# A 16-head attention stage with its small-bank uses and GpSimd's masks in another order

**Trace summary.** How to read it: one execution, slowest core, us unless ns; L and a number is a source line. 1 busy time by engine, 2 the same in 40 slices (tenths; PEclk the granted TensorE clock), 3 DMA queues, 4 the chain that set the end, 5 groups by cost and what they waited for, 6 DMA issues and landing times.

```text
span 2747.6 us, 58757 instructions
## 1 busy us (share of the span) xinstructions
PE 2374.9 (86%) x24102; PEld 1589.2 (58%) x24102; DVE 1697.9 (62%) x3980; ACT 1138.3 (41%) x1655; POOL 917.1 (33%) x1092
## 2 busy tenths in 40 slices
PE   5766899898699769999999999999977884897999
PEld 4633667677455445555555555555544663555776
DVE  3785444443587658888888878888655456663111
ACT  3034233232133316666666656666534240334333
POOL 0245222322477425444444444444221003320000
PEclk8589899998799859999999999999988886998999
DMA  3034213222110000000000000000000001000000
GB/s 127 1 108 170 76 48 92 60 60 67 31 36 29 8 1 2 5 5 2 5 2 5 2 5 5 2 5 2 2 1 1 1 1 62 2 2 1 1 8 9
DMA packets 71527, 71.91 MB, mean 26 GB/s; under 512 B 51040, under 2 KB 64480, under 8 KB 68832
## 3 DMA queue, kind: packets, MB, share of 16 engines
q1 hardware_dynamic: 68944, 66.36, 7.4%
q10 hardware_dynamic: 2320, 1.79, 0.2%
HBM read 43.90 MB, written 24.25 MB: 25 GB/s over the span
## 4 chain that ended last, share of the span: by engine, by line
PE 48%; DVE 13%; issue 2%; ACT 1%; POOL 1%; DMA 1%; POOLq 0%; SPq 0%; DVEq 0%; PEldq 0%; another core or an unknown queue 0%; ACTq 0%
PE turned L418 8%; PE values L433 7%; DVE negM L715 6%; PE pair L412 5%; PE pair L1636 4%; PE turned L1618 4%; PE misc L485 3%; PE misc L514 1%; PE turned L588 1%; DVE negM L786 1%; PE misc L466 1%; PE misc L522 1%; PE turned L1536 1%; DVE acc L761 1%; PE turned L1348 1%
## 5 line engine op out<-in xcount | busy, mean ns | idle before, releaser
L688 ACT ACTIVATE PX<-turned 128x1024 f32<-128x1024 f32 (+1 forms) x640 | 615.5, 1001 | 569.3 <-PE turned L418 340.7
L715 DVE TENSOR_REDUCE negM<-pair 128x2 bf16<-128x512 f32 x1024 | 668.8, 693 | 168.3 <-PE pair L412 154.3
L418 PE MATMUL turned<-qs,qk 32*128 32x256 f32 x4096 | 352.3, 402 | 21.1 <-ACT PX L688 15.3
L412 PE MATMUL pair<-kf_bf,qk_bf 32*128 32x256 bf16 x2048 | 324.1, 273 | 13.1 <-DVE negM L715 5.5
L418 PEld LDWEIGHTS turned<-qs,qk 32*128 32x128 f32 x4096 | 248.4, 185 | 77.8 <-issue 65.6
L433 PE MATMUL values<-PX,values_of_heads 128*32 128x256 f32 x4096 | 274.9, 386 | 0.2 <-ACT PX L688 0.2
L906 POOL TENSOR_SCALAR qs<-mix,keep 128x256 f32<-128x256 f32 x160 | 149.1, 941 | 341.5 <-PE turned L418 314.7
L925 POOL TENSOR_TENSOR qk_bf<-mix,head_mask 128x1024 bf16<-128x1024 f32 x80 | 154.2, 1928 | 198.8 <-ACT mix L697 131.6
L412 PEld LDWEIGHTS pair<-kf_bf,qk_bf 32*128 32x128 bf16 x2048 | 132.3, 93 | 142.4 <-DVE negM L715 113.1
L908 POOL TENSOR_SCALAR qk<-mix,head_mask,setup_sum 128x256 f32<-128x256 f32 x320 | 173.4, 555 | 0.0
L433 PEld LDWEIGHTS values<-PX,values_of_heads 128*32 128x32 f32 x4096 | 107.0, 109 | 94.1 <-issue 43.3
(11 more groups left out here) (472 smaller groups left out, 4372.4 us busy)
## 6 DMA issues: line engine op xcount, KB each, us to landing
values_of_heads<-relay_on SPq DMA_DIRECT2D x16, 576.0 KB, 4.4
relay_mixed<-mix SPq DMA_DIRECT2D x8, 640.0 KB, 3.0
PX<-relay_mixed SPq DMA_DIRECT2D x8, 640.0 KB, 4.3
relay_on<-late SPq DMA_DIRECT2D x4, 1152.0 KB, 5.2
relay_on<-mix SPq DMA_DIRECT2D x4, 1152.0 KB, 5.2
relay_v<-V64s SPq DMA_DIRECT2D x4, 1040.0 KB, 5.5
relay_v<-late SPq DMA_DIRECT2D x4, 1040.0 KB, 5.5
V64s<-relay_v SPq DMA_DIRECT2D x4, 1040.0 KB, 7.3
```

The source lines that it names most:

```text
L412: mm = pe.matmul(PAIR[:, r % 2, t * S:(t + 1) * S], qm_bf[v % 2][strip(r), ORDER[k], t * P:(t + 1) * P], kf_bf[v % 2][strip(r), :], start= ...
L418: mm = pe.matmul(bank[r][:, t * S:(t + 1) * S], km[u % 2][strip(r), ORDER[k], t * P:(t + 1) * P], qs[u % 2][strip(r), k // 2, :], start=t ...
L688: act.activation(PX[:, slot:slot + 2, 0:cols], ST[half][:, :, 0:cols], ACT.Exp, scale=8 ** -0.5).then_inc(done["ex_exped"], 1)
L715: dve.tensor_reduce(negM[:, k // 2, :, 32 * r + SHIFT_ROW[ORDER[k]]], PAIR[:, r % 2, :].rearrange("p (t s) -> p t s", t=NT), X_AXIS, ALU.m ...
```

**Old kernel.**

| what | value |
|---|---|
| time, median of 3 runs | 2731.24 us (2719.75 to 2747.33) |
| the profiled execution's own time | 2749.38 us |
| its span | 2747.6 us |
| mean granted TensorE clock | 0.909 |
| TensorE products busy | 86% of the span |
| VectorE, ScalarE, GpSimd busy | 62%, 41%, 33% |

**Reference program.**

```python
q = jnp.einsum('btc,hdc->bhtd', x, Wq)
k = jnp.einsum('btc,hdc->bhtd', x, Wk)
...
v = jnp.einsum('bthe,bted->bhtd', mix_v, proj_v)
scores = jnp.einsum('bhid,bhjd->bhij', q * scale, k)
probs = jax.nn.softmax(scores, axis=-1)
attn = jnp.einsum('bhij,bhjd->bihd', probs, v)
gate_o = jnp.einsum('btc,hec->bthe', x, Wd)
_, sel_o = jax.lax.top_k(gate_o, K)
mask_o = jax.nn.one_hot(sel_o, E, dtype=x.dtype).sum(axis=3)
res = jnp.einsum('bthe,bthd,efd->bthf', mask_o, attn, Wo)
```

**Patch.** On TensorE the second half of the value product goes ahead of the transposes, the first pair of scores and the first turned scores go ahead of the output projection and the mask products, and the query projection goes behind the second pair and the second turned scores. The wait for the shift row moves from the head of the turned scores to just before the products that read it. ScalarE's copies and GpSimd's masks follow the new order.

```diff
@@ heads_pe, turned(j)
                 if j == 0:
-                    pe.wait_ge(done["ex_shift_ready"], s + 1)
                     pe.wait_ge(done["cr_k_ready"], s + 1)
                 for t in range(NT):
                     for i in range(2):
                         rows = slice(64 * i, 64 * i + 64)
                         pe.matmul(bank[2 * j + i][:, t * S:(t + 1) * S], qk64[s % 3][rows, 2 + t, j * P:(j + 1) * P], qk64[s % 3][rows, j, :], start=t == 0, stop=False)
+                if j == 0:
+                    pe.wait_ge(done["ex_shift_ready"], s + 1)
...
+            if ep:
+                values(2 * s - 1)
             if own:
                 pe.wait_ge(done["ex_max_taken"], 4 * s + 4)
                 pe.wait_ge(done["cr_k_ready"], min(s + 2, 4 * B))
                 for t in range(NT):
                     mm = pe.transpose(MISC[:, :].bitcast(BF16)[:, t * P:(t + 1) * P], negM[:, 0, t, :], ident_bf[:, :])
                 mm.then_inc(done["ex_max_turned"], 1)
-            if ep:
-                values(2 * s - 1)
+            if nx:
+                score_pair(0)
+            if own:
+                turned(0)
             if s >= 12 and s % 4 == 0:
...
                 mm.then_inc(done["l0f_g"], 1)
             if nx:
-                score_pair(0)
+                score_pair(1)
             if own:
-                turned(0)
+                turned(1)
             if n2:
...
                 mm.then_inc(done["ex_q_projected"], 1)
-            if nx:
-                score_pair(1)
             if own:
-                turned(1)
                 values(2 * s)
@@ heads_act
+            if own:
+                exps(2 * s)
             if 0 <= g < 4 * B:
                 act.wait_ge(done["l0f_g"], g + 1)
...
             if own:
-                exps(2 * s)
+                exps(2 * s + 1)
             if n2:
                 act.wait_ge(done["ex_q_projected"], s + 3)
...
-            if own:
-                exps(2 * s + 1)
@@ heads_pool
                 pool.tensor_tensor(qk64_bf[v % 2][:, 0:2, :], qk64[v % 3][:, 0:2, :], one, ALU.mult)
-                pool.wait_ge(done["cr_k_ready"], v + 1)
-                pool.tensor_tensor(qk64_bf[v % 2][:, 2:4, :], qk64[v % 3][:, 2:4, :], one, ALU.mult).then_inc(done["ex_bf_ready"], 1)
...
                 ins.then_inc(done["l0f_maskblocks"], 1)
+            if n2:
+                pool.wait_ge(done["cr_k_ready"], v + 1)
+                pool.tensor_tensor(qk64_bf[v % 2][:, 2:4, :], qk64[v % 3][:, 2:4, :], one, ALU.mult).then_inc(done["ex_bf_ready"], 1)
```

More of the change, by code:

```diff
@@ L1117, in heads_pool @@
         def heads_pool(pool, s):
-            if 0 <= s + 2 < 4 * B:
-                v = s + 2
-                one = c("ones")[:, 0:1].unsqueeze(2).broadcast_to([P, 2, S])
+            n2, g = 0 <= s + 2 < 4 * B, s - 7
+            v = s + 2
+            one = c("ones")[:, 0:1].unsqueeze(2).broadcast_to([P, 2, S])
+            if n2:
                 pool.wait_ge(done["cr_q_ready"], v + 1)
@@ L1124, in heads_pool @@
                 pool.tensor_tensor(qk64_bf[v % 2][:, 0:2, :], qk64[v % 3][:, 0:2, :], one, ALU.mult)
-                pool.wait_ge(done["cr_k_ready"], v + 1)
-                pool.tensor_tensor(qk64_bf[v % 2][:, 2:4, :], qk64[v % 3][:, 2:4, :], one, ALU.mult).then_inc(done["ex_bf_ready"], 1)
-            g = s - 7
             if 0 <= g < 4 * B:
```

**Estimate beforehand.** It took TensorE, nearly gap-free, as bounding the steady 16-head steps: products plus two small waits. Saving 32 us of waits and returning 7 us through VectorE, net 24 to 25, gave 2707 us, between 2685 and 2730.

**Effect.** Faster: a run takes 1.2% less time than it did.

The changed kernel takes 2702.64 us (median of 4 runs, 2698.37 to 2710.26). The kernel before, with one more run beside them, takes 2737.72 us. The ratio is 0.9875 with a 95% interval of 0.9844 to 0.9907, so it is 1.25% faster, 34 us (0.0125 x 2737.72; 25 to 43 by the interval).

The account below looks back on a forecast made before the run.

Parts of the forecast that it names:

- The two waits would go: TensorE's waits for ScalarE's key copy before the transposes and for GpSimd before the mask products both go, 32 us.
- The value product covers 0.78 us, 24 in all, and the masks' new place another 8: On TensorE, the 1.97 us value product hides each 0.78 us wait before the transposes; later mask products lose their 8.3 us.
- GpSimd's new order takes its wait away: GpSimd makes the masks before its second bf16 copy, helping remove the mask products' 8.3 us wait for GpSimd.
- The second bf16 copy just in time: GpSimd's second bf16 copy, now after the masks, hides behind the value product and is expected just in time.
- 7 us come back through VectorE in the early steps: In the eight steps before the ninth, second scores wait for VectorE's maxima, an estimated 0.8 us each, 7 in all.
- Net 24 to 25 us, about 0.9%: Whole kernel: 32 us of waits saved, less 7 us returning through VectorE, gives 24 to 25 us, about 0.9%.
- the likeliest forecast, within 1%: Whole kernel's time within 1% of before, chance 0.52; faster by over 1% had 0.42, slower by over 1% 0.06.

**Why the prediction was right in the direction and short in the size.**

**The main cause.** The kernel before was held by a chain in each 16-head step: key projection, ScalarE's copy, GpSimd's bf16 copy, GpSimd's masks, mask products. TensorE met it twice: for 0.78 us before the transposes, and again before the mask products, for about 0.65 us in the steps behind VectorE's top-two work (the choice of the experts) and 0.13 in others. In 7 or 8 of the 22 steps in which the whole staging is in flight (steps 8 to 29) its clock fell to half at that second place. The change breaks the chain at both places, by the value product before the transposes and by the mask products' later place. In the traces these 22 steps went from 273 to 276 us down to 233: 27.8 us at full clock and 12 to 15 us of clock. The whole kernel became 34 us faster by the ratio of 0.9875 (medians 2737.72 and 2702.64 us). The time outside those 22 steps differs from one execution to the next: the changed kernel's is 7.8 us shorter than in the first trace of before and 6.8 longer than in the second, 3.0 of it in the first eight steps, where the changed kernel's trace starts at half clock and that one does not. The interval of 25 to 43 us holds 27.8 as well, so that the clock is part of the gain is shown by the traces and not by the whole kernel's time. The mask products' later place was not run by itself; the query projection's move, ScalarE's order and the shift row's wait went with it and were not taken apart.

**The two waits would go: right.** The wait for ScalarE before the transposes was 24 us in the kernel before, 16.3 of them under the buffer `qk` and the rest under another name:

```profile
PE misc L989 <- ACT qk_third L1065: 7.8, 10, 0.8
```

These and the 8.3 us before the mask products are gone but for one wait of 0.8 us.

**The value product covers 0.78 us, 24 in all, and the masks' new place another 8: added up as if each could be had alone, which does not hold.** With the value product moved ahead alone the kernel before did not change, ratio 0.999 (0.9973 to 1.0006): the 0.78 us moved down the chain, and the wait for GpSimd rose from 8.3 to 24.5 us. With the value product alone put back in the changed kernel the ratio is 0.9913, some 10 us slower than the change (0.0038 x 2738; 14.5 us in the traced steps 8 to 29), not 24. The sum for both together came out near the truth since the change breaks the chain at both places. A wait's total is the gain only if nothing else on the same chain ends just behind it.

**GpSimd's new order takes its wait away: right in the kernel before, not needed in the changed one.** Put back alone in the changed kernel it cost nothing that can be measured (ratio 0.9875 in both), because the mask products stand late enough. Taken alone in the kernel before it gave 0.9934, 18 us.

**The second bf16 copy just in time: right.** In one step of the changed kernel it ended at 497.89 us and the scores that need it started at 498.06. In another, where it ran beside VectorE's top-two work, it took 1.23 us instead of 1.04, and the weight load of the scores waited 0.18 us for it.

**7 us come back through VectorE in the early steps: right in sum, in part by luck.** The waits of the second pair of scores in steps 1 to 7 were 0.62 us in three of them and 1.24 to 1.35 in four, 7.0 in all. The predicted 0.8 in each of eight steps makes 6.4, and its own terms (2.4 us of VectorE against 1.8 of TensorE) give 0.6, which is what the three steps show; the four longer waits are the steps behind the top-two work, which the prediction did not tell apart. With VectorE's first maxima moved ahead of its reciprocal and product these waits fell to 3.8 us, so its order is nearly half of them.

**Net 24 to 25 us, about 0.9%: the step that failed is the sum, which had no term for the clock.** The prediction named the moving granted clock only as a reason for a wide range. Two-us windows of the kernel before show a fall (start and end, length, busy time of PE, its weight loads, DVE, ACT and POOL with instruction counts, granted TensorE clock, DMA share, GB/s), and behind them the rows of TensorE in it:

```profile
492.00:494.00 2.00, 2.00 (x19) 2.00 (x18) 0.18 (x2) 1.02 (x1) 0.27 (x1) 1.00 0.00 0
494.00:496.00 2.00, 1.22 (x8) 0.80 (x8) 1.86 (x6) 0.60 (x1) 0.41 (x1) 1.00 0.00 0
496.00:498.00 2.00, 1.75 (x16) 1.61 (x15) 1.79 (x4) 0.00 (x0) 2.00 (x3) 1.00 0.00 0
498.00:500.00 2.00, 1.60 (x36) 1.48 (x38) 0.80 (x3) 0.12 (x1) 0.34 (x1) 0.75 0.00 0
500.00:502.00 2.00, 2.00 (x12) 1.20 (x8) 1.29 (x2) 0.27 (x1) 0.00 (x0) 0.50 0.03 8
502.00:504.00 2.00, 2.00 (x16) 1.22 (x16) 0.00 (x0) 1.34 (x2) 0.00 (x0) 0.90 0.00 0
```

```profile
495.66 0.27 PE L989 MATMUL misc<-ident_bf,negM 128*128 128x128 bf16 x2 [0.78 <-ACT qk L1065]
495.78 1.97 PE L981 MATMUL values<-V64s,PX 128*128 128x65 f32 x16
498.40 1.45 PE L1013 MATMUL misc<-late,values_of_heads 128*64 128x32 f32 x32 [0.65 <-POOL late L1136]
...
500.18 1.92 PE L964 MATMUL turned<-qk 64*128 64x256 f32 x8
```

TensorE waited 0.78 us, worked 1.97, waited 0.65, and then the granted clock (the third number from the end) went from 1.00 to 0.50; the turned products took 1.92 us instead of 1.03. The Trainium skill, TensorE: Matmul & The Clock Gate, Part 1, says that "the default state is throttled, and activity releases the throttle"; the trace agrees as far as the clock fell behind the two waits and came back with unbroken work. In all eight half-clock steps of this trace the fall began within the mask products or in the wait just before them. The two traces of before have 15 such steps: eleven of the 22 that wait 0.78 and then about 0.65 us, four of the twelve that wait 0.78 and then 0.13, and none of the ten that wait 0.78, work for some 4 us (the output projection is among it) and then wait 0.67 for VectorE.

With the second wait taken away by GpSimd's order alone, one of 22 steps was left at half clock, in the fastest of that kernel's ten runs; in the changed kernel with the first wait back there was none. With the first wait covered by the value product alone, and the one for GpSimd grown to 1.0 to 1.5 us, there were nine. So the half clock goes with the wait for GpSimd before the mask products: the three traces that have it show 7 to 9 such steps, the five without it one or none. That wait is not the only condition, and why one step of a kind falls and the next does not stays open.

The 24 to 25 us are near the 27.8 measured at full clock, which alone would be 1.0%; the clock's share came on top. The gain of 1.25% lies outside the likeliest forecast, within 1%, and the measured time lies in the range.

**What to carry to other kernels.**

Before a wait is counted as gain, follow what released it one step further: if the next operation of the same chain is only a little behind, moving work in front of the first wait moves the wait, and both places have to be broken. Short waits in a stage that TensorE bounds can cost more than their length, so look for half-clock stretches behind them and price those too. When work is moved on one engine, check what a second engine in fixed program order now does last: moving one pair of maxima ahead on VectorE was worth another 7 us in the traced 16-head steps.

**What the runs showed of the hardware.**

In the kernel before the granted clock halved in 11 of 22 steps with waits of 0.78 and about 0.65 us, although TensorE worked 1.97 us between them and never waited longer; each such step lost 1.5 to 3.0 us. With one wait of 1.0 to 1.5 us in a step (the value product moved ahead alone) it halved in 9 of 17. Taking away the second wait, worth 5.6 us in the traced steps by itself, gave 16 to 19 us there with the clock.

GpSimd's masks took 1.60 us beside VectorE's top-two work and 1.24 or 1.25 apart from it, and the add that ends that work took 0.75 us instead of 0.42. The Trainium skill, SBUF — State Buffer, section "SBUF: two separate sides", says that VectorE and GpSimd share one pair of ports as an exclusive lock, which a VectorE instruction with two SBUF inputs takes against a GpSimd instruction that reads SBUF. The add has two SBUF inputs and the masks are made from SBUF; both being longer side by side agrees with it, though no run here separates the ports from other causes.
